# The first set of expert tiles ends one group earlier, and its first tiles are worked on ahead of the last routing

### What is the reference?

```python
# x, ctx: (32, 128, 128); mask: (32, 128, 128); E = 8 experts, F = 512
def xattn(v, k, q, mask, W_merge, b_merge):
    scores = einsum('bqd,bkd->bqk', q, k) / sqrt(128)
    scores = where(mask, -1e9, scores)
    atted = swapaxes(einsum('bqk,bkd->bqd', softmax(scores), v), -1, -2)
    return einsum('bdl,ol->bdo', atted, W_merge) + b_merge

def ffn(h, Wr, W1, b1, W2, b2):
    x = h.reshape(4096, 128)
    probs = softmax(x @ Wr)
    idx, p_max = argmax(probs), max(probs)
    outs = [gelu(x @ W1[e] + b1[e]) @ W2[e] + b2[e] for e in range(8)]
    return p_max * outs[idx]          # each token keeps its own expert

x = x + tanh(g_xattn) * xattn(ctx, ctx, layernorm(x), mask, W_merge, b_merge)
out = x + tanh(g_ffn) * ffn(layernorm(x), Wr, W1, b1, W2, b2)
```

### Which lines change?

GA goes from 5 to 4, so that the first set has 16 - 7 = 9 tiles and the second 30. SyncE reads the offsets of up to six tiles at once instead of one before each load. ScalarE normalizes tiles 0 and 1 and copies tile 0's turned form ahead of the last routing exponential; TensorE turns tiles 0 and 1 and multiplies tile 0 up ahead of the last ranks, with five more filler matmuls (`busy`). VectorE reads the first experts and copies tile 0's weights one group earlier, and the operations of `tiles_taken` move from the end of group iteration 8 to tile 1. Functions that are only moved stand in the diff twice.

```diff
@@ -31,7 +31,7 @@
 
 UN = 3
 STEP = 2 * UN
-GA = 5
+GA = 4
 NA = GA * G - (E - 1)
 NB = TILES - NA
 RA = -(-NA // STEP)
@@ -338,27 +338,39 @@
                          zrow[:, :].unsqueeze(1).broadcast_to([P, E, PW])).then_inc(zero_out, 16)
 
 
-            def start_of(s):
-                starts, t = (st_ai, s) if s < NA else (st_i, s - NA)
-                return sp.value_load(starts[0:1, t:t + 1], min_val=0, max_val=E * REGION - P)
-
-            def load(s, start):
+            starts = []
+
+            def load_starts(s):
+
+                row = (st_ai[0:1, s:min(s + STEP, NA)] if s < NA else st_i[0:1, s - NA:min(s - NA + STEP, NB)])
+                _, values = nc.values_load_multi_w_load_instructions(
+                    row, engines=(mybir.EngineType.SP,), min_val=0, max_val=E * REGION - P,
+                    skip_runtime_bounds_check_because="starts are sums of counts of rows within the table")
+                starts[:] = values
+
+            def load(s):
                 if s >= STEP:
 
                     sp.wait_ge(staged, s - (STEP - 1))
                     sp.wait_ge(normed_t, s - (STEP - 1))
-                sp.dma_start(hx[s % STEP][:, :], table[bass.ds(start, P), :]).then_inc(tile_in[s % STEP], 16)
+                sp.dma_start(hx[s % STEP][:, :],
+                             table[bass.ds(starts[row_of(s)[1]], P), :]).then_inc(tile_in[s % STEP], 16)
 
             sp.wait_ge(tables_a, 1)
-            starts = [start_of(s) for s in range(UN)]
-            sp.wait_ge(zero_out, 16)
-            sp.wait_ge(row_out_a, 16 * GA * G)
             for s in range(NA):
-                load(s, starts[s] if s < UN else start_of(s))
+                if row_of(s)[1] == 0:
+                    load_starts(s)
+                if s == 0:
+                    sp.wait_ge(zero_out, 16)
+                    sp.wait_ge(row_out_a, 16 * GA * G)
+                load(s)
             sp.wait_ge(tables_b, 1)
-            sp.wait_ge(row_out_b, 16 * (B - GA * G))
             for s in range(NA, TILES):
-                load(s, start_of(s))
+                if row_of(s)[1] == 0:
+                    load_starts(s)
+                if s == NA:
+                    sp.wait_ge(row_out_b, 16 * (B - GA * G))
+                load(s)
 
         @block.gpsimd
         def _(pool):
@@ -534,6 +546,21 @@
                 nc.scalar.activation(logv[:, g % 2, :], rows[:, bs, C_VAR], ACT.Ln, bias=eps[:, 0:1]).then_inc(log2, 1)
                 sc.wait_ge(log2, g + 1)
                 nc.scalar.activation(rows[:, bs, C_RSTD], logv[:, g % 2, :], ACT.Exp, scale=-0.5).then_inc(rstd2, 1)
+
+            def norm_tile(s):
+
+                sc.wait_ge(tile_in[s % STEP], s // STEP * 16 + 16)
+                if s >= UN:
+                    sc.wait_ge(t_turned, s - (UN - 1))
+                h = hx[s % STEP]
+                nc.scalar.activation(hln[s % UN][:, :], h[:, 0:D], ACT.Identity, bias=h[:, C_SHIFT:C_SHIFT + 1],
+                                     scale=h[:, C_RSTD:C_RSTD + 1]).then_inc(normed_t, 1)
+
+            def turn_copy(s):
+                sc.wait_ge(t_turned, s + 1)
+                if s >= UN:
+                    sc.wait_ge(up_done, s - (UN - 1))
+                nc.scalar.copy(htt[s % UN][:, :], ht_ps[s % 2][:, 0:P]).then_inc(t_up, 1)
 
             def route_exp(g):
                 sc.wait_ge(scaled, g + 1)
@@ -585,26 +612,15 @@
                     softmax_exp(i)
                 if i + 1 < NG:
                     q_copy(i + 1)
+                if i == NG + 1:
+                    norm_tile(0)
+                    norm_tile(1)
+                    turn_copy(0)
                 route_exp(i - 2)
 
 
             nc.scalar.preload_act_table_set("gelu_and_others")
 
-
-            def norm_tile(s):
-
-                sc.wait_ge(tile_in[s % STEP], s // STEP * 16 + 16)
-                if s >= UN:
-                    sc.wait_ge(t_turned, s - (UN - 1))
-                h = hx[s % STEP]
-                nc.scalar.activation(hln[s % UN][:, :], h[:, 0:D], ACT.Identity, bias=h[:, C_SHIFT:C_SHIFT + 1],
-                                     scale=h[:, C_RSTD:C_RSTD + 1]).then_inc(normed_t, 1)
-
-            def turn_copy(s):
-                sc.wait_ge(t_turned, s + 1)
-                if s >= UN:
-                    sc.wait_ge(up_done, s - (UN - 1))
-                nc.scalar.copy(htt[s % UN][:, :], ht_ps[s % 2][:, 0:P]).then_inc(t_up, 1)
 
             def gelu(s):
                 u = s % UN
@@ -617,14 +633,12 @@
                                                 bias=w1s[u][:, F + c:F + c + 1])
                 last.then_inc(gelu_done, 1)
 
-            norm_tile(0)
-            for s in range(TILES + 1):
+            for s in range(1, TILES + 1):
                 if s + 1 < TILES:
                     norm_tile(s + 1)
                 if s < TILES:
                     turn_copy(s)
-                if s >= 1:
-                    gelu(s - 1)
+                gelu(s - 1)
 
         @block.vector
         def _(dve):
@@ -970,11 +984,6 @@
                 scale_logits(i - 2)
                 first_candidate(i - 2)
                 one_hot(i - 2)
-                if i == NG + 1:
-                    dve.wait_ge(w_in, 48)
-                    dve.wait_ge(tables_a, 1)
-                    load_experts(e_ai[0:1, 0, 0:STEP])
-                    stage_weights(0)
                 if i < NG + 1:
                     residual(i - 1)
                 if i < NG:
@@ -999,7 +1008,11 @@
                     table_first_experts()
                 if i == GA + 3:
                     table_first_starts()
-                    tiles_taken()
+                if i == NG:
+                    dve.wait_ge(w_in, 48)
+                    dve.wait_ge(tables_a, 1)
+                    load_experts(e_ai[0:1, 0, 0:STEP])
+                    stage_weights(0)
 
 
             count_all()
@@ -1012,6 +1025,7 @@
                 if s >= 4:
                     finish(s - 4)
                 if s == 1:
+                    tiles_taken()
                     tiles_left()
                 if s == 2:
                     table_experts()
@@ -1125,6 +1139,24 @@
                     last = nc.tensor.matmul(k_ps[:, 0:E * (G - d)], ones_b[:, :], hot[:, k, d:G, :], start=False,
                                             stop=(g == NG - 1 and d == G - 1), skip_group_check=True)
                 last.then_inc(counted, 1)
+
+            def turn(s):
+                pe.wait_ge(normed_t, s + 1)
+                if s >= 2:
+
+                    pe.wait_ge(t_up, s - 1)
+                nc.tensor.transpose(ht_ps[s % 2][:, 0:P], hln[s % UN][:, :], ident[:, :]).then_inc(t_turned, 1)
+
+            def up(s):
+                u = s % UN
+                pe.wait_ge(t_up, s + 1)
+                pe.wait_ge(w1_staged, s + 1)
+                if s >= UN:
+                    pe.wait_ge(gelu_done, s - (UN - 1))
+                for c in range(FC):
+                    cs = slice(P * c, P * c + P)
+                    last = nc.tensor.matmul(up_ps[u][:, cs], w1s[u][:, cs], htt[u][:, :], start=True, stop=True)
+                last.then_inc(up_done, 1)
 
             def busy(to, n):
 
@@ -1160,8 +1192,15 @@
                     counts(i - 3)
                 if 2 < i < NG + 1:
                     mix(i - 1)
+                if i == NG + 1:
+                    busy(s_ps[1], 3)
                 if i < NG + 2:
                     logits(i - 2)
+                if i == NG + 1:
+                    turn(0)
+                    busy(s_ps[1], 2)
+                    up(0)
+                    turn(1)
                 if i + 1 < NG:
                     turn_q(i + 1)
                 if i < NG + 1:
@@ -1182,24 +1221,6 @@
             pe.wait_ge(x1_t_up, NG)
             pe.wait_ge(shifted, NG)
 
-            def turn(s):
-                pe.wait_ge(normed_t, s + 1)
-                if s >= 2:
-
-                    pe.wait_ge(t_up, s - 1)
-                nc.tensor.transpose(ht_ps[s % 2][:, 0:P], hln[s % UN][:, :], ident[:, :]).then_inc(t_turned, 1)
-
-            def up(s):
-                u = s % UN
-                pe.wait_ge(t_up, s + 1)
-                pe.wait_ge(w1_staged, s + 1)
-                if s >= UN:
-                    pe.wait_ge(gelu_done, s - (UN - 1))
-                for c in range(FC):
-                    cs = slice(P * c, P * c + P)
-                    last = nc.tensor.matmul(up_ps[u][:, cs], w1s[u][:, cs], htt[u][:, :], start=True, stop=True)
-                last.then_inc(up_done, 1)
-
             def down(s):
                 u = s % UN
                 pe.wait_ge(gelu_done, s + 1)
@@ -1214,13 +1235,12 @@
                                             stop=(c == FC - 1))
                 last.then_inc(dn_done, 1)
 
-            for s in range(TILES + 2):
+            for s in range(2, TILES + 2):
                 if s < TILES:
                     turn(s)
-                if 1 <= s <= TILES:
+                if s <= TILES:
                     up(s - 1)
```

(3 more changed lines are left out.)

### Where does the old version spend its time?

One profiled execution on the slowest core, in us unless ns is written; L12 is line 12 of the kernel. 1 busy time (PEld: TensorE's weight loads), 2 busy tenths in 40 slices (PEclk: granted clock), 3 DMA queues, 4 the chain that ended last, 5 costly groups with the idle time before them and its releaser, 6 DMA issues. The chain is left out here.

```text
span 149.4 us, 4109 instructions
## 1 busy us (share of the span) xinstructions
PE 129.0 (86%) x1080; PEld 118.7 (79%) x1085; DVE 119.1 (80%) x549; ACT 110.1 (74%) x381; POOL 92.2 (62%) x126
## 2 busy tenths in 40 slices
PE   0998799979879889515999999999999999999991
PEld 0365587878869877414999999999999999999980
DVE  0579878999998889969998999888788788788620
ACT  3364877989789574344688888888888888888760
POOL 7348883388787777776822785555555555555563
PEclk9999999999999999955799999999999999999998
DMA  4899999997111111115431332222222222200010
GB/s 120 187 411 402 421 440 431 424 371 170 58 41 37 58 56 55 60 55 124 114 80 54 77 92 87 74 57 76 68 62 68 68 72 65 73 35 18 35 32 0
DMA packets 12150, 19.54 MB, mean 131 GB/s; under 512 B 2241, under 2 KB 8900, under 8 KB 11616
## 3 DMA queue, kind: packets, MB, share of 16 engines
q1 hardware_dynamic: 9392, 14.72, 29.4%
q0 software_dynamic: 2304, 4.37, 8.6%
q10 hardware_dynamic: 432, 0.20, 0.7%
HBM read 14.36 MB, written 5.37 MB: 132 GB/s over the span
## 5 line engine op out<-in xcount | busy, mean ns | idle before, releaser
L475 POOL DMA_INDIRECT out<-ob,oidx x39 | 39.5, 1013 | 33.4 <-DVE ob L913 31.6
L616 ACT ACTIVATE act<-bank,w1s 128x128 f32<-128x128 f32 x156 | 44.5, 369 | 10.5 <-PE bank L1200 10.3
L1200 PE MATMUL bank<-htt,w1s 128*128 128x128 f32 x312 | 42.7, 281 | 0.0
L1213 PE MATMUL bank<-w2s,act 128*128 128x128 f32 x312 | 41.3, 275 | 0.3 <-ACT act L616 0.3
L1200 PEld LDWEIGHTS bank<-htt,w1s 128*128 128x128 f32 x312 | 39.3, 198 | 0.3 <-ACT htt L607 0.3
L433 POOL DMA_INDIRECT table<-rows,slot x32 | 32.4, 1012 | 11.0 <-issue 10.2
L1213 PEld LDWEIGHTS bank<-w2s,act 128*128 128x128 f32 x312 | 38.0, 192 | 0.5 <-ACT act L616 0.5
L895 DVE COPY w1s<-w 128x516 f32 x39 | 18.1, 465 | 9.6 <-ACT act L616 8.3
L600 ACT ACTIVATE hln<-hx 128x128 f32<-128x128 f32 x39 | 19.7, 507 | 1.7 <-DMA hx<-table 1.7
L899 DVE COPY w2s<-w 128x512 f32 x39 | 19.1, 489 | 0.0
L913 DVE SCALAR_TENSOR_TENSOR ob<-bank,gp,xz 128x128 f32<-128x128 f32 x39 | 13.2, 339 | 4.2 <-PE bank L1213 4.2
(11 more groups left out here) (142 smaller groups left out, 203.2 us busy)
## 6 DMA issues: line engine op xcount, KB each, us to landing
hx<-table SPq DMA_DIRECT2D x39, 67.0 KB, 2.1
w<-in_w SPq DMA_DIRECT2D x1, 2064.0 KB, 18.4
w<-in_w SPq DMA_DIRECT2D x1, 2048.0 KB, 22.6
xs<-in_x SPq DMA_DIRECT2D x3, 512.0 KB, 7.3
ct<-in_ctx_t SPq DMA_DIRECT2D x1, 1024.0 KB, 11.3
cn<-in_ctx_n SPq DMA_DIRECT2D x1, 1024.0 KB, 13.8
out<-ob,oidx POOLq DMA_INDIRECT x39, 2.3
table<-zrow SPq DMA_DIRECT2D x1, 536.0 KB, 27.3
```

The source lines that it names most:

```text
L475: nc.gpsimd.indirect_dma_start(out=out, out_offset=bass.IndirectOffsetOnAxis(ap=oidx[u][:, 0:1].bitcast(U32), axis=0), in_=ob[u][:, :], in ...
L616: last = nc.scalar.activation(act[u][:, cs], up_ps[u][:, cs], ACT.Gelu, bias=w1s[u][:, F + c:F + c + 1])
L1200: last = nc.tensor.matmul(up_ps[u][:, cs], w1s[u][:, cs], htt[u][:, :], start=True, stop=True)
L1213: last = nc.tensor.matmul(dn_ps[u][:, 0:D], act[u][:, cs], w2s[s % STEP][:, cs], start=(c == 0), stop=(c == FC - 1))
```

### How fast was the old version?

| what | before |
|---|---|
| time, median of 3 | 151.29 us (151.17 to 152.01) |
| profiled execution | 151.26 us, of which the span is 149.4 us |
| TensorE busy | 129.0 us (86%) |
| VectorE busy | 119.1 us (80%) |
| ScalarE busy | 110.1 us (74%) |
| GpSimd busy | 92.2 us (62%) |
| first set's offsets written (L811) | starts at 63.71 us, 0.18 us |
| last four scatters (L433) | start at 69.56 to 73.69 us |
| second set's offsets written (L857) | starts at 79.75 us |
| granted TensorE clock, 65 to 72 us | 0.50 |
| granted TensorE clock, 74 to 140 us | 1.00 |
| normalization of tiles 0 and 9 (L600) | starts at 68.58 and 84.17 us |

### What happened to the run time?

Faster: a run takes 0.6% less time than it did.

| | before | after |
|---|---|---|
| median | 151.85 us (20 executions) | 151.19 us (20 executions) |
| ratio after / before | | 0.994, 95% interval 0.991 to 0.9969 |
| span of the profiled execution | 149.4 us | 148.7 us |
| weights of tile 6 ready (start + duration of the copy) | 81.51 us | 81.15 us |
| up projection of tile 6 / of tile 9 starts | 82.06 / 87.75 us | 81.25 / 87.01 us |

The kernel became faster by 0.6%.

The account below looks back on a forecast made before the run. VectorE's list up to tile 6 was the bound at the start, TensorE's pace after. Weights 6 at 82.3 to 83.3 us, less 0.55 slack, make TensorE 0.2 to 1.2 late: about +0.6 us, 151.9 us predicted, range 150.0 to 153.2.

Parts of the forecast that it names:

- the place: At tile 6, VectorE's unchanged list meets TensorE with 0.55 us of slack; VectorE lateness beyond that delays every later tile.
- the start: First offsets come one group earlier: loads start near 61 instead of 66.24 us, tile 0 multiplied near 65.5 instead of 70.03.
- the rank read: VectorE at the last routing: ranks stand behind the first up projection, so the read comes at 67.7 to 68.7, before 67.67.
- the sum's sign: Whole kernel: the terms sum to about +0.6 us, so slower; chances faster 0.31, within half a per cent 0.29, slower 0.40.
- the second table as a new wait: VectorE's second table, ready at 80.0 before, comes later and gates tile 9, just in time or some tenths late.
- The other side as it was named: Ranks not late, clock up, VectorE's start waits shrink: most of TensorE's 2 us half clock saved, 149.9 us; faster 0.31.

### Why was the prediction wrong?

**What caused the gain.** The loads, 5.3 us earlier, and the first tiles worked on ahead of the last routing bring TensorE to tile 6 early, so that it no longer sets when this tile starts; VectorE then does, and it is ready 0.36 us earlier too. For two engines meet at tile 6, and the later one sets when the steady pace of 1.9 us a tile begins: from the start of tile 6's up projection to the end of the span each profile shows 67.3 to 67.5 us, before, after and in all six experiments. Before the change TensorE was the later one (82.06 us, weights ready at 81.51). After it VectorE is (weights ready at 81.15, start at 81.25). The gain is the 0.8 us between 82.06 and 81.25: 0.36 us by which VectorE comes earlier, and most of the 0.55 us of slack that TensorE's head start uses up. VectorE is not earlier because it waits less: from 49.5 us until these weights are ready it stands still for 3.45 us, against 3.29 before, but it works 28.26 us instead of 28.71, as the first table has 12 columns instead of 18 and, among others, the w2 copy of tile 0 took 0.43 us instead of 0.60. With five weight copies of VectorE left out, tile 6 started at 80.23 and the span was 147.6 instead of 148.7 us, so a further 1.0 us of the head start is held back by VectorE and not by the clock in the profiled execution. (The ratio to before fell from 0.994 to 0.9859, by three executions, with an interval of 0.9792 to 0.9926 that overlaps that of the change.)

**Right: the place.** The prediction named tile 6 as the point where VectorE's list meets TensorE, with 0.55 us of slack, and took VectorE's list up to there as equal in sum but for where its parts stand. The traces bear this out but for 0.45 us, by which the list became shorter.

**Right: the start.** It had the first load near 61 us and tile 0 near 65.5; they came at 60.90 and 64.96.

**Wrong: the rank read.** The rank read is VectorE's first operation on the ranks of the last group. The step that failed had it at 67.7 to 68.7 us, later than the 67.67 of before, because the last one-hot would come near 67 and the last ranks would stand behind the first up projection. It came at 66.64. With the 0.8 us of work on taken tiles moved behind it, the rank read would by VectorE's list alone have come at 66.9; to place it at 67.7 to 68.7 was to put in a new wait of 0.8 to 1.8 us for the ranks. The wait was 0.35 us. The last one-hot was 0.6 us later than before (66.11 against 65.52), not over 1 us: the last five operations of the first table, 1.0 us ahead of it before (62.81 to 63.80), had moved one group earlier too, which the prediction left out, and the one-hot of the group before came only 0.29 us later (60.51 against 60.22). TensorE had started the up projection 0.5 us earlier than assumed and at the full clock (1.13 us for eight matmuls), so it was free for the ranks, and VectorE waited 0.35 us. Between one-hot and rank read there had been 2.15 us before, filled with the read of the experts and two copies; now there are 0.53. All this brings VectorE 1.03 us earlier; the 0.8 us of work on taken tiles, moved behind it, take most of that back, and 0.36 us are left at tile 6. The prediction had the weights of tile 6 ready at 82.3 to 83.3 us; they were ready at 81.15.

**Wrong with it: the sum's sign.** It added up to +0.6 us; measured was -0.6% (interval 0.991 to 0.9969, so 0.3 to 0.9% faster). That the range of 150.0 to 153.2 us holds the measured median of 151.19 says little, as it holds that of the kernel before (151.85) too. The way the time moved is the other one, and faster, with 0.31, had been held less likely than slower, with 0.40.

**Wrong: the second table as a new wait.** It was to come later and to gate tile 9 by some tenths. It came 0.36 us earlier (its last but one operation at 79.39 instead of 79.75), the load of tile 9 was issued at 80.80, and the up projection of tile 9 kept the pace, at 87.01.

**The other side as it was named.** The strongest way to a faster kernel was that the ranks are not late, the clock stays up, and most of TensorE's 2 us of half clock are saved, for 149.9 us. The ranks were not late, and TensorE was 2.0 us ahead at tile 4. That did not reach the end because VectorE's list stops it at tiles 5 and 6, the bound that the prediction itself had used. The clock fell to 0.50 all the same, from 69 to 72 us, and took 1.1 us of the head start between tiles 1 and 2; in this execution that cost no time, as VectorE held tile 6 back anyway.

**What each part brought.** The shorter first set alone made the kernel slower (ratio 1.0045, 1.0007 to 1.0083). VectorE then stood still for 1.66 us until the last logits, at a clock that had fallen earlier, and had the weights of tile 6 ready at 82.41; TensorE, whose tile 0 started at 69.90 as before and whose half clock lasted until about 75 us instead of 73, came later still, at 82.99. With the shorter first set and six filler matmuls on TensorE the ratio was 1.0005 (0.9966 to 1.0044): the wait fell to 0.38 us in the profiled execution, but the times don't settle what the clock costs. With VectorE's read of the experts and the copies of tile 0's weights put into that wait, and the work on taken tiles moved to tile 1, without fillers, the ratio was 0.9964 (0.9929 to 1.0), and the weights of tile 6 were ready at 81.14 us, as in the full change. The early first tiles, the fillers and the row reads then bring TensorE to tile 6 at 81.25 instead of 81.91 us in the traces; by the times (0.9964 against 0.994) this last part is too small to be told apart. Putting back only the old order of ScalarE and TensorE gave 0.9958 (0.9915 to 1.0), which settles nothing about it. Which of the three, fillers, early tiles and row reads, is needed was not tried one by one. Without the shorter first set the rest of the change took 157.28 us in one execution, 5.3 us above the kernel before: VectorE stood still for 5.13 us behind the load of tile 0.

### What carries over to other kernels?

When two engines meet at one tile, write down for each when it gets there before and after: a head start on one is worth only what the other's arrival leaves, here 0.8 of 5.1 us. When work moves along an engine's list, add up the list up to the step in question and put a wait on top only if another engine's arrival gives it: here that wait was 0.35 us, and to assume 0.8 to 1.8 turned the sign. Moving work along an engine that is busy throughout changes nothing in the sum of its list, but it does if the work lands in a wait: look for the wait that the rest of the change opens, here 1.66 us, and fill it. Work put ahead of a critical step on an engine that runs in order must have its inputs by then, or the step waits for them, as the 5.13 us with the long first set show.

### What did the runs show of the hardware that was not expected?

- With only the first set shorter, and so an earlier load, the clock fell earlier and the kernel was slower: with TensorE busy for 0.38 and 0.26 us of two microseconds, its mean granted clock fell from 1.00 to 0.76 and then 0.50, while it was still 1.00 in the kernel before; the last turns took 1.11 us instead of 0.66, the last logits 1.88 instead of 1.48. With six filler matmuls in the gaps it stayed at 1.00 until 64 us. The Trainium skill, "TensorE: Matmul & The Clock Gate", section "What's actually happening", has the two levels, 1.2 and 2.4 GHz, set by how busy the array has been; the traces agree on the two levels (eight up projection matmuls took 1.06 us at a clock of 1.00 and 2.07 us at 0.50).
- Six offsets read by SyncE as a row took about 1.2 us from the end of the table's last operation to the first load (59.70 to 60.90); three single reads with their checks took 2.35 us in the kernel before (63.89 to 66.24).
- ScalarE's table load for GELU took 1.28 us. It began 0.01 us after the exponential ahead of it (65.99 + 0.23), and the next normalization began 0.02 us after it (66.23 + 1.28, then 67.53). The Trainium skill, "ScalarE: Activation LUTs", section "What ACT_TABLE_LOAD costs", has about 1283 ns for the load, which agrees, and some 1380 ns of a drain besides, 2.66 us in all; here no such time is seen ahead of the load or behind it, and the measurement decides.
